# Softmax attention and a scan layer on one core: inverse sums spread by DMA, the first image's values formed inside its first block

## The diff under test

- `spread_sums` and `spread_copy` go. SyncE's queue stores the inverse of a block's sums (128 partitions x 4) to memory and loads them back as one row of 512 for all 128 partitions. `rinv` and `rb_sb` get two buffers. `finish` multiplies through a view that undoes the order of the row, at tile 10 of the next block and not 8.
- `denominators` of an image's seventh block run at tile 1 and not 2.
- Image 0's value projections leave the set-up and are done in block 0, one chunk each fourth tile, through `pj_ps`.
- Image 0's key differences are taken by GpSimd from the copied keys (`k32`) and not by VectorE from the accumulator.
- The waits that ordered work on `pj_ps` by the spread copy now go by the inverse.

```diff
+        rinv = sb("rinv", [C, 2, QT])
+        rb_sb = sb("rb_sb", [C, 2, QB])
+        inv_d = nc.dram_tensor("inverse_rows", (BLOCKS, C * QT), F32, kind="Internal").ap()
...
+        def den_slot(i):
+            return 1 if i == NB - 2 else 2
...   (SyncE, for each block n)
+                    sp.wait_ge(inv_done, n + 1)
+                    sp.dma_start(inv_d[n].rearrange("(p i) -> p i", i=QT), rinv[:, n % 2, :]).then_inc(inv_out, 16)
+                    sp.wait_ge(inv_out, 16 * (n + 1))
+                    after(sp, on_done, n - 1)
+                    sp.dma_start(rb_sb[:, n % 2, :], inv_d[n:n + 1, :].to_broadcast([C, QB])).then_inc(rb_in[n % 2], 16)
                     sp.wait_ge(t_done, n + 1)
...   (GpSimd)
+            def difference(c):
+                pool.wait_ge(k_cp32, c + 1)
+                first, second = slice(c * BANK, c * BANK + HALF), slice(c * BANK + HALF, (c + 1) * BANK)
+                if c == 0:
+                    nc.gpsimd.tensor_copy(kd[:, first], k32[:, 0, 0:HALF])
+                else:
+                    nc.gpsimd.tensor_tensor(kd[:, first], k32[:, c % 2, 0:HALF], k32[:, 1 - c % 2, HALF:BANK], ALU.subtract)
+                nc.gpsimd.tensor_tensor(kd[:, second], k32[:, c % 2, HALF:BANK], k32[:, c % 2, 0:HALF],
+                                        ALU.subtract).then_inc(k_diff, 1)
             for c in range(CK):
-                key_low(0, c)
+                difference(c)
+                if c:
+                    key_low(0, c - 1)
+            key_low(0, CK - 1)
...   (TensorE)
             def project_v(b, c):
+                pe.wait_ge(h_done, b * CK + c + 1)
+                after(pe, v_l, b * CK + c)
                 if b == 0:
-                    after(pe, v_l, c - 1)
-                    dst = s_ps[:, c % 2, :]
+                    pe.wait_ge(q_l, 3 if c >= 6 else 2)
...
             for c in range(CK):
                 project_k(0, c)
                 if c < 2:
                     project_q(c)
-                project_v(0, c)
                 for j in range(QT):
                     row_scores(c * QT + j)
...
+                    if n == 0 and t % GT == 0:
+                        project_v(0, t // GT)
                     if wrapped(g, 2 * GT) is not None:
                         project_v(*wrapped(g, 2 * GT))
-                    if n and t == 2:
+                    if n and t == den_slot(i):
                         denominators(n - 1)
-                    if n and t == 6:
-                        spread_sums(n - 1)
...   (ScalarE)
-                high_v(0, c)
...
+                    if n == 0 and t % GT == 1:
+                        high_v(0, t // GT)
...
-                    if n and t == 7:
-                        spread_copy(n - 1)
...   (VectorE)
-                dve.wait_ge(rb_cp, n + 1)
+                dve.wait_ge(rb_in[n % 2], 16 * (n // 2 + 1))
                 o = om_ps[:, n % 2, :]
-                nc.vector.tensor_tensor(o, o, rb_sb[:], ALU.mult).then_inc(on_done, 1)
+                turned = o.rearrange("c (i p) -> c i p", i=QT)
+                nc.vector.tensor_tensor(turned, turned, rb_sb[:, n % 2, :].rearrange("c (p i) -> c i p", i=QT),
+                                        ALU.mult).then_inc(on_done, 1)
...
-                difference(0, c)
                 if c < 2:
                     low_q(c)
-                low_v(0, c)
...
+                    if n == 0 and t % GT == 1:
+                        low_v(0, t // GT)
...
-                    if n and t == 3:
+                    if n and t == den_slot(i) + 1:
                         inverse(n - 1)
-                    if n and t == 8:
+                    if n and t == 10:
                         finish(n - 1)
```

More of the change, by code:

```diff
@@ L72, in softmax_attention @@
         den = sb("den", [C, QB])
-        rinv = sb("rinv", [C, QT])
-        rb_sb = sb("rb_sb", [C, QB])
+        rinv = sb("rinv", [C, 2, QT])
+        rb_sb = sb("rb_sb", [C, 2, QB])
+        inv_d = nc.dram_tensor("inverse_rows", (BLOCKS, C * QT), F32, kind="Internal").ap()
         def psum(name, shape):
@@ L92, in softmax_attention @@
             sem(n) for n in ("s_pe", "exp_done", "hi_done", "lo_done", "sum_done", "pv_pe"))
-        den_pe, inv_done, rb_pe, rb_cp, on_done, t_done = (
-            sem(n) for n in ("den_pe", "inv_done", "rb_pe", "rb_cp", "on_done", "t_done"))
+        den_pe, inv_done, inv_out, on_done, t_done = (
+            sem(n) for n in ("den_pe", "inv_done", "inv_out", "on_done", "t_done"))
+        rb_in = [sem(f"rb_in{i}") for i in range(2)]
         BN = CK + 3
@@ L190, in group_means @@
                     pe.wait_ge(q_l, (b - 1) * NB + NB - 1)
+                    pe.wait_ge(inv_done, (b - 1) * NB + NB - 3)
                 pe.matmul(pj_ps[:, 0:2], gavg[:], mom[:], start=True, stop=True).then_inc(gn_pe, 1)
@@ L199, in project_q @@
                 else:
-                    pe.wait_ge(rb_cp, n - 2)
+                    after(pe, inv_done, n - 2)
                 if n >= 2 and n % NB == 0:
@@ L206, in project_q @@
                     pe.wait_ge(v_l, (n // NB) * CK + 4)
+                if n >= 2 and n % NB == 2:
+                    pe.wait_ge(v_l, (n // NB) * CK + (CK if n > NB else 6))
                 s = n % NB
@@ L212, in project_k @@
                 if b == 0:
-                    after(pe, k_diff, c - 1)
+                    after(pe, k_cp32, c - 1)
                     dst = om_ps[:, c % 2, :]
@@ L217, in project_k @@
                     after(pe, k_diff, b * CK + c)
-                    pe.wait_ge(rb_cp, n if c >= 1 else n - 1)
+                    pe.wait_ge(inv_done, n)
                     if c >= 5:
@@ L221, in project_k @@
                     if c == 0:
-                        pe.wait_ge(inv_done, n)
                         pe.wait_ge(q_l, n + 2)
@@ L227, in project_v @@
             def project_v(b, c):
+                pe.wait_ge(h_done, b * CK + c + 1)
+                after(pe, v_l, b * CK + c)
                 if b == 0:
-                    after(pe, v_l, c - 1)
-                    dst = s_ps[:, c % 2, :]
+                    pe.wait_ge(q_l, 3 if c >= 6 else 2)
                 else:
                     n = b * NB - 1
-                    pe.wait_ge(v_l, b * CK + c)
                     pe.wait_ge(k_diff, (b + 1) * CK)
-                    pe.wait_ge(rb_cp, n)
+                    pe.wait_ge(inv_done, n)
                     if c >= 4:
@@ L239, in project_v @@
                         pe.wait_ge(inv_done, n + 1)
-                    dst = pj_ps[:]
                 for i in range(GT):
                     kt = c * GT + i
-                    mm = pe.matmul(dst[:, i * C:(i + 1) * C], hn[:, kt * C:(kt + 1) * C], wvo[:], start=True, stop=True)
+                    mm = pe.matmul(pj_ps[:, i * C:(i + 1) * C], hn[:, kt * C:(kt + 1) * C], wvo[:], start=True, stop=True)
                 mm.then_inc(vp_pe, 1)
@@ L261, in scores @@
                 if t < 2:
-                    if g < 2:
-                        pe.wait_ge(v_l, CK)
                     pe.wait_ge(sh_done, QT * (n + 1))
@@ L282, in weigh @@
                 if g == 0:
-                    pe.wait_ge(k_diff, CK)
+                    pe.wait_ge(k_cp32, CK)
                 o, r = om_ps[:, n % 2, :], g % RING
@@ L290, in denominators @@
                 pe.wait_ge(sum_done, (n + 1) * KT)
+                pe.wait_ge(q_l, min(n + 3, BLOCKS))
                 if n % NB == NB - 1 and n + 1 < BLOCKS:
@@ L294, in denominators @@
                     pe.wait_ge(k_diff, (n // NB + 2) * CK)
[L295 to L298, removed]
+                after(pe, inv_done, n)
                 for i in range(QT):
@@ L301, in denominators @@
                 mm.then_inc(den_pe, 1)
[L303 to L312, removed]
             pe.wait_ge(w_in, 160)
@@ L353, in _ @@
             denominators(BLOCKS - 1)
-            spread_sums(BLOCKS - 1)
         @block.scalar
@@ L383, in high_v @@
                     act.wait_ge(pv_pe, (b * NB - 1) * KT + (c + 1) * GT)
-                src = s_ps[:, c % 2, :] if b == 0 else pj_ps[:]
-                nc.scalar.copy(v_hi[:, c * GT:(c + 1) * GT, :].rearrange("p a c -> p (a c)"), src).then_inc(v_h, 1)
+                nc.scalar.copy(v_hi[:, c * GT:(c + 1) * GT, :].rearrange("p a c -> p (a c)"), pj_ps[:]).then_inc(v_h, 1)
             def shifts(n):
@@ L416, in normalise @@
                                      bias=gb[:], scale=ga[:]).then_inc(h_done, 1)
[L418 to L421, removed]
             nc.scalar.preload_act_table_set("natural_log_exp_and_others")
@@ L464, in _ @@
                             normalise(b + 1, t - (KT - CK))
-            spread_copy(BLOCKS - 1)
         @block.vector
@@ L477, in difference @@
                 dve.wait_ge(k_cp32, b * CK + c + 1)
-                after(dve, k_l, b * CK)
-                src = om_ps[:, c % 2, :] if b == 0 else pj_ps[:]
+                dve.wait_ge(k_l, b * CK)
+                src = pj_ps[:]
```

(7 more changed lines are left out.)

## What the kernel has to compute

```python
h = group_norm(x, norm_w, norm_b).transpose(0, 2, 3, 1)
q, k, v = h @ Wq + bq, h @ Wk + bk, h @ Wv + bv          # (4, 4096, 128)
scores = einsum('bnc,bmc->bnm', q, k) * 128 ** -0.5
o = softmax(scores) @ v @ Wo + bo
x = x + o
...                                                      # second layer: scan attention and experts
```

## Where the time went without the edit

| what | value |
|---|---|
| median of 3 runs | 2888.69 us (2887.95 to 2891.39) |
| the profiled execution: its time, its span | 2888.39 us, 2886.6 us |
| TensorE (PE) busy | 2684.3 us, 93% of the span |
| VectorE (DVE) busy | 2257.9 us, 78% |
| ScalarE (ACT) busy | 1860.3 us, 64% |
| GpSimd (POOL) busy | 1759.8 us, 61% |
| PE in 40 slices of the span, tenths | 5999999999999999999999999968789998998888 |
| DVE in 40 slices | 5788777788887788787778878525888898898996 |
| granted TensorE clock, 17.4 to 76 us | 0.81 |
| granted TensorE clock, 138 to 200 us | 1.00 |

### One profiled run, no edit

The page is one execution under the profiler, slowest core; times in us unless marked ns, Lnnn a source line. Parts: engine busy times, 40 slices in busy tenths (PEclk is TensorE's granted clock), DMA queues, the critical chain, the costliest instruction groups (busy, mean ns, idle before and its releaser), DMA issues. The chain is left out here.

```text
span 2886.6 us, 37812 instructions
## 1 busy us (share of the span) xinstructions
PE 2684.3 (93%) x11363; PEld 1942.6 (67%) x11363; DVE 2257.9 (78%) x3469; ACT 1860.3 (64%) x3400; POOL 1759.8 (61%) x1441
## 2 busy tenths in 40 slices
PE   5999999999999999999999999968789998998888
PEld 3788877788887788886788888734445555555443
DVE  5788777788887788787778878525888898898996
ACT  3666677666676667667766666747766665665540
POOL 1677767777776777776777777824544444443430
PEclk8999999999999999999999999989999999999889
DMA  1000000000000000000000000033323323323220
GB/s 62 1 8 4 5 8 5 34 4 8 5 5 4 5 37 5 5 8 5 4 5 8 4 5 8 4 96 140 125 99 132 114 79 145 104 83 129 89 77 26
DMA packets 39165, 122.35 MB, mean 42 GB/s; under 512 B 6352, under 2 KB 8976, under 8 KB 29744
## 3 DMA queue, kind: packets, MB, share of 16 engines
q1 hardware_dynamic: 38960, 119.93, 11.8%
HBM read 102.55 MB, written 17.37 MB: 42 GB/s over the span
## 5 line engine op out<-in xcount | busy, mean ns | idle before, releaser
L174 POOL TENSOR_TENSOR p_lo<-pf,p_hi 128x512 fp32r<-128x512 f32 x1024 | 1322.9, 1295 | 452.3 <-ACT p_hi L403 449.4
L398 ACT ACTIVATE pf<-s_ps 128x512 f32<-128x512 f32 x1024 | 613.7, 599 | 542.2 <-PE s_ps L273 540.7
L501 DVE TENSOR_REDUCE mx<-m_ps 128x1 f32<-128x512 f32 x1024 | 703.1, 688 | 325.6 <-PE m_ps L254 318.6
L517 DVE TENSOR_TENSOR sum_ps<-sum_ps,pf 128x512 f32<-128x512 f32 x960 | 661.7, 689 | 23.6 <-ACT pf L398 23.3
L403 ACT CAST p_hi<-pf 128x512 fp32r<-128x512 f32 x1024 | 629.1, 614 | 0.0
L271 PE MATMUL s_ps<-q_hi,kd_hi 128*128 128x512 f32 x1024 | 427.6, 418 | 0.0
L886 POOL TENSOR_TENSOR acc<-acc,ay 128x512 f32<-128x512 f32 x192 | 255.7, 1332 | 281.7 <-DVE ay L1223 281.2
L254 PE MATMUL m_ps<-kp,q_hi 128*128 128x512 f32 x1024 | 405.6, 398 | 20.6 <-DVE mx L501 19.8
L285 PE MATMUL om_ps<-p_hi,v_hi 128*128 128x512 f32 x1024 | 400.9, 392 | 4.6 <-POOL p_lo L174 4.6
L272 PE MATMUL s_ps<-q_hi,kd_lo 128*128 128x512 f32 x1024 | 399.7, 390 | 0.0
L273 PE MATMUL s_ps<-q_lo,kd_hi 128*128 128x512 f32 x1024 | 399.7, 390 | 0.0
(11 more groups left out here) (213 smaller groups left out, 3680.8 us busy)
## 6 DMA issues: line engine op xcount, KB each, us to landing
bq<-weight_rows SPq DMA_DIRECT2D x64, 1024.0 KB, 4.9
xb<-in_x_dram SPq DMA_DIRECT2D x8, 1024.0 KB, 6.1
tokens<-xb SPq DMA_DIRECT2D x32, 256.0 KB, 2.0
tp<-tokens SPq DMA_DIRECT2D x32, 256.0 KB, 5.3
rb<-norm_rows SPq DMA_DIRECT2D x32, 256.0 KB, 4.2
tv<-tokens SPq DMA_DIRECT2D x32, 256.0 KB, 5.4
out_dram<-tv SPq DMA_DIRECT2D x32, 256.0 KB, 2.4
bq<-in_L_attn_W_kv_dram SPq DMA_DIRECT2D x1, 1024.0 KB, 8.2
```

The costliest lines, as they stand in the source:

```text
L174: nc.gpsimd.tensor_tensor(p_lo[:, r, :], pf[:, r, :], p_hi[:, r, :].bitcast(F32), ALU.subtract).then_inc(lo_done, 1)
L398: nc.scalar.activation(pf[:, g % RING, :], s_ps[:, g % 2, :], ACT.Exp, scale=SCALE).then_inc(exp_done, 1)
L501: nc.vector.tensor_reduce(mx[:, n % 2, sub, chunk:chunk + 1], m_ps[:, j % 2, :], AX.X, ALU.max).then_inc(m_max, 1)
L517: nc.vector.tensor_tensor(sum_ps[:], sum_ps[:], p, ALU.add).then_inc(sum_done, 1)
```

## Measured

The edit saved 1.3% of the run time.

The kernel after takes 2850.89 us (median of 4 runs, 2849.48 to 2854.18) and the kernel before 2888.32 us (4 runs, 2884.74 to 2891.39). The ratio is 0.9872, 95% interval 0.9855 to 0.989: 1.3% faster. The profiled execution of after took 2849.48 us.

A forecast was written before the change was run, and what follows sets the result against it. TensorE was taken as the limit of the attention stage, so only time taken off it there counts. Terms -26 - 2 - 18 + 6.5 + 5, about -34 us, gave 2855 us, range 2842 to 2869.

The forecast's parts named there:

- The spread: Attention blocks: the four full-precision matmuls spreading the inverse sums leave TensorE, 0.81 us in each of 32 blocks, -26 us.
- Waits on the spread copy: Attention blocks: the projections' waits on the copy of the spread sums go with the matmuls, perhaps -2 us.
- The set-up ahead of the first block: First image's set-up: values and key differences leave the chain, a chunk falls from 6.68 to 4.4 us, eight chunks -18 us.
- The values inside block 0: First block, where TensorE is full: value projections return as eight groups of 0.81 us, +6.5 us.
- The end: After the last block: nothing hides the round trip through memory of about 7 us and the second layer waits, +5 us.
- The way to a slower kernel that was named: Each block: round trip of 14 us or more, VectorE waits 3 us, TensorE stalls 1.4 us, +45 us, 2900 us; slower 0.06.

## Looking back

### Why the prediction was right

**The cause.** The main cause of the gain is that the four full-precision matmuls that spread the inverse of the softmax sums in each block of 512 queries left TensorE, which had no idle time for them. With those matmuls put back at their old place, their result read by nobody and waited for by nobody, the kernel took 2879.1 us instead of 2850.9, and the 31 blocks behind the first inverse took 1734.8 us instead of 1705.4. With the spread by DMA but the first image left as before, it took 2856.9 us, 32 us less than the 2888.8 us of before on that chip.

**The spread, forecast at -26 us: 0.81 us in each of 32 blocks.** It measured 0.93 us in each of 31, -28.7 us. The step was right and a little small, since it took the time from the matmuls' start to the next score matmul; that score matmul's successor also comes later, and the tile behind lasts 1.70 us instead of 1.59. A cost in a pipeline is better read over two periods, or from block to block (54.01 against 53.08 us). The last block's spread is part of the end, not of this sum.

**Waits on the spread copy, "perhaps -2 us".** The blocks lost 6.6 us beyond those 28.7. At the end of each image, key projections of the next image share one accumulator bank with these steps, and two waits of theirs are gone from the trace. The wait for the copy came to 2.5 us in all, so this term was about right. The other, 2.9 us for the inverse, had no term in the forecast. It hung not on the spread but on where a block's sums are reduced: at tile 2 of the next block (a tile is 128 keys), right ahead of the first key projection, which then waited some 1 us for the inverse. The change moved that reduction to tile 1 in those blocks, and the projection starts without a wait. Neither wait returns when only the matmuls do, and the 31 blocks then still lie 5.85 us under before. That this rest is the two waits is read from the traces and by subtraction; no run put either back alone.

**The set-up ahead of the first block, forecast at -18 us** (a chunk of 512 keys from 6.68 to 4.4 us): -16.3 us in the two traces. A chunk at full clock took 4.02 us, better than forecast. Others took 4.9 to 5.0 us, with the clock granted at 0.54 in the longest of them, and the first two 7.30 and 6.71 us. Those two also hold a query projection each, and in the second TensorE's pair of key matmuls took 1.91 us where it took 1.02 us at full clock; in a run with the same set-up code and 1.02 us there, the second chunk took 5.28 us. The forecast had one length for all eight chunks and no term for the clock. Both halves of the change count: with the values back in the set-up it was 24.8 us longer, and with the differences back on VectorE 7.4 us longer. The clock was another in that execution, so this total is not the price of the subtractions alone; at a like clock a chunk with them took 0.9 us more (5.96 against 5.03 us).

**The values inside block 0, forecast at +6.5 us: +9.0 us.** Eight groups at 0.9 us each (0.81 and again 0.09 in the tile behind) make 7.2 us. Most of the rest is one wait of 1.45 us at tile 24, where the value projection and a query projection want the same bank.

**The end, forecast at +5 us: +4.1 us.** Behind the last block nothing covers the trip through memory, and from the inverse to the multiply it takes 5.86 us instead of 2.12; the multiply itself takes 0.35 us longer.

**The sum.** -28.7 - 6.6 - 16.3 + 9.0 + 4.1 = -38.5 us, against a forecast of -34 us and 37.4 us measured between the medians. Part of this agreement is luck: the blocks gained 7.3 us more than forecast, and the first image 4.2 us less (-7.3 against -11.5 us). The unchanged second layer varied by up to 7.4 us among the profiled executions, so neither total decides between terms of this size; the distances between marks inside the attention stage do.

**The way to a slower kernel that was named, a round trip of 14 us or more that makes VectorE late in each block, did not happen.** In the block read from the trace, the small store and the load of 256 KB together took about 5.4 us from the inverse, and 11.2 us lay between inverse and multiply. VectorE waited for the row once, behind the last block. The store of 2 KB alone cost 2.00 us there, from its issue (1837.49) to the issue of the load that waits for it (1839.49). The Trainium skill, page "DMA: Bandwidth & Descriptors", section "Anatomy of one DMA — SWDGE (gpsimd) path", gives about 2 us of fixed cost for a transfer of any size, for another way of issuing; this trace comes to that behind the last block, but in block 1 the same step took 1.42 us (132.13 to 133.55), and the median of the 32 stores from issue to landing was 1.4 us, so that here the fixed cost was mostly smaller.

### What to carry to other kernels

Where one engine is full for a whole stage, a small step on it costs its full length each time, even if its result is needed late; a transfer with a few microseconds of latency is a good substitute once the consumer is moved far enough back, and only its last instance shows. Read such a cost from period to period and not from one instruction. Look also through that engine's own waits for steps that stand right ahead of their consumer: here a reduction moved one tile earlier, and a copy that went, seem to have taken about 6 us of waits with them. In a latency chain through several engines, ask what on the chain still waits for a link before moving it to a slower engine: the same move made the set-up 7.4 us shorter (0.9 us a chunk at a like clock) or 9.5 us longer, by whether the values stood behind it. And before a chain's length is compared between two traces, compare the clock that was granted in them.

### What the runs showed of the hardware that was not expected

- The same multiply of 128x512 elements on VectorE took 690 ns with the row read in order and 1082 ns (median of 32) with the row read at a step of four elements, 16 bytes. It was off the critical path but for the last one. The Trainium skill, page "SBUF — State Buffer", section "Door 1: The DMA port swizzle", says that reads crossing to a new 16-byte line each time pay a penalty; this agrees, and the size here is 1.57 times. No run varied the step alone, so that the lines are the cause is not shown.
- The clock granted in the set-up differed from one execution to the next and moved a chunk by about 1 us: 4.02 us at 1.00 and 5.03 us at 0.54 in one trace. Two kernels with the same set-up code had it low at different places and differ by 2.0 us (62.16 and 60.16). With the subtractions on VectorE it stayed at 0.50 through chunks of 5.96 us. Why it stayed low there is open: before, with longer chunks (6.68 us), was granted 0.75 between 30 us and the end of the set-up, and the kernel with the values back, with chunks of 8.4 us, 0.73.
- GpSimd took 0.72 us for a difference of 128x256 elements, both operands in SBUF, that took VectorE 0.48 us with one operand read from the accumulator.
